# Six constant matmuls between the two sets of rank matmuls of a graph kernel's filter stage

### What does this kernel compute?

```python
def filter_layer(nodes, edges, edge_index, W1, b1, W2, b2):   # the first layer
    x = softplus(edges @ W1 + b1) - log(2)
    x = x @ W2 + b2
    msg = nodes[edge_index[1]] * x                 # nodes[dst], dst is sorted
    return segment_sum(msg, edge_index[0], num_segments=12500)   # by src, unsorted

h = maximum(layernorm(x), 0)
x = x + filter_layer(h, edge_attr_128, stack([src, dst]), W1, b1, W2, b2)
h = maximum(layernorm(x), 0)
x = x + rgcn(h, src, dst, edge_type_8, ...)       # second layer: two relational convolutions
```

### Which lines change?

In each step of the first part that has the `others` matmuls (251 of 252), six matmuls of a constant 128x128 bf16 tile by 384 columns of a constant bf16 tile follow them. They accumulate in the columns 128 to 511 of the ranks' bank, which nothing reads. They wait for nothing of their own and signal nothing.

```diff
         ranks = g.bank[6][:, 0:NBX]
+        unread = g.bank[6][:, P:]
+        FILL = 6
...
                         for j in range(TG):
                             nc.tensor.matmul(ranks, so.others[:, :], one_hot[s.slot(2, 3)][:, :, j], start=False, stop=True,
                                                    skip_group_check=True)
+                        for _ in range(FILL):
+                            nc.tensor.matmul(unread, g.ones3[:, :], g.bias3[:, 0:512 - P], start=False, stop=True, skip_group_check=True)
                     if s.live(2, NA):
                         need(pe, s_one, s.at(2) + 1)
                         for j in range(TG):
                             ins = nc.tensor.matmul(ranks, so.earlier[:, :], one_hot[s.slot(2, 2)][:, :, j], start=False, stop=True,
                                                    skip_group_check=True)
```

### What does the profiler show before the change?

How to read it: one execution, slowest core, us unless ns; L and a number is a source line. 1 busy time by engine, 2 the same in 40 slices (tenths; PEclk the granted TensorE clock), 3 DMA queues, 4 the chain that set the end, 5 groups by cost and what they waited for, 6 DMA issues and landing times. The chain is left out here.

```text
span 7048.6 us, 101994 instructions
## 1 busy us (share of the span) xinstructions
PE 5516.1 (78%) x28365; PEld 4081.9 (58%) x28365; DVE 3971.3 (56%) x10900; ACT 2095.5 (30%) x4143; POOL 5308.7 (75%) x5105
## 2 busy tenths in 40 slices
PE   5888888888888868788878787777677777777777
PEld 3444444567777757666656555555555555555555
DVE  7777777678888855555555555554333333333333
ACT  6777777644444433111111111111000000000000
POOL 4777777788888876777777777776777777777776
PEclk9999999999999987666666666666555555556666
DMA  6766676599999975222222222221222222222222
GB/s 176 183 180 185 181 183 165 154 183 192 193 192 189 188 152 168 58 58 58 58 58 58 57 58 58 58 58 50 57 59 59 59 58 58 59 58 59 59 59 52
DMA packets 816532, 748.55 MB, mean 106 GB/s; under 512 B 126421, under 2 KB 719249, under 8 KB 815637
## 3 DMA queue, kind: packets, MB, share of 16 engines
q1 hardware_dynamic: 578020, 401.11, 22.4%
q0 software_dynamic: 237296, 340.25, 21.5%
q10 hardware_dynamic: 630, 0.39, 0.0%
HBM read 574.58 MB, written 165.86 MB: 105 GB/s over the span
## 5 line engine op out<-in xcount | busy, mean ns | idle before, releaser
L2168 POOL DMA_INDIRECT got<-h_dram,etcol x3322 | 3224.9, 971 | 1049.4 <-issue 1013.4
L2291 DVE SCALAR_TENSOR_TENSOR hacc<-bank,hacc 128x256 f32 (+1 forms) x3322 | 1178.6, 355 | 2311.2 <-PE bank L2180 1189.4
L2180 PE MATMUL bank<-share,got 128*128 128x128 f32 x4436 | 1105.6, 401 | 599.5 <-DMA got<-h_dram,etcol 598.2
L2180 PEld LDWEIGHTS bank<-share,got 128*128 128x128 f32 x4436 | 930.9, 284 | 1034.4 <-DMA got<-h_dram,etcol 986.8
L1653 POOL DMA_INDIRECT msg_dram<-total,idx x1008 | 978.1, 970 | 330.1 <-issue 286.9
L1668 POOL DMA_INDIRECT acc_dram<-total,idx x653 | 1023.4, 1567 | 208.6 <-issue 199.8
L2233 ACT ACTIVATE hacc<-ones_f 128x2048 f32<-128x2048 f32 (+1 forms) x196 | 290.8, 1484 | 1899.4 <-DVE umade L2306 1899.4
L2207 PE MATMUL bank<-rcnt,chosen 7*128 7x512 f32 (+45 forms) x784 | 713.6, 1007 | 137.8 <-issue 126.5
L2180 PE MATMUL bank<-hot,got 128*128 128x128 f32 x2208 | 543.8, 397 | 290.4 <-DMA got<-h_dram,etcol 289.2
L2180 PEld LDWEIGHTS bank<-hot,got 128*128 128x128 f32 x2208 | 456.2, 280 | 505.8 <-DMA got<-h_dram,etcol 484.7
L2199 PE MATMUL bank<-wrel,umade 128*128 128x128 f32 x3136 | 700.1, 413 | 0.0
(11 more groups left out here) (273 smaller groups left out, 8674.0 us busy)
## 6 DMA issues: line engine op xcount, KB each, us to landing
edges<-in_edge_attr SPq DMA_DIRECT2D x415, 256.0 KB
unit<-msg_dram SPq DMA_DIRECT2D x616, 129.0 KB
got<-h_dram,etcol POOLq DMA_INDIRECT x3322
low<-rows_dram SPq DMA_DIRECT2D x164, 256.0 KB
win<-split_dram SPq DMA_DIRECT2D x416, 96.0 KB
low<-rows_dram SPq DMA_DIRECT2D x252, 128.0 KB
acc_dram<-zeros SPq DMA_DIRECT2D x200, 128.0 KB
made<-acc_dram SPq DMA_DIRECT2D x147, 128.0 KB, 3.3
```

Source lines behind the costliest of these rows:

```text
L2168: pool.indirect_dma_start(got[k][:, j, :], None, g.h_dram[which][:, :], bass.IndirectOffsetOnAxis(ap=source[:, c:c + 1], axis=0)).then_inc ...
L2180: ins = nc.tensor.matmul(columns[j][:, 0:P], got[k][:, j, :], equal, start=True, stop=True)
L2291: v.scalar_tensor_tensor(to, columns[j].rearrange("p (a n) -> p a n", n=NARROW), 1.0, to, ALU.mult, ALU.add).then_inc(s_sum, 1)
```

### How fast was the old version?

| what | value |
|---|---|
| median of the runs | 7042.04 us |
| profiled execution, its own time | 7050.26 us |
| span of the profiled execution | 7048.6 us |
| window 540 to 720 us: PE, DVE, ACT, POOL busy | 154.01, 131.42, 138.20, 137.01 of 180 us |
| same window, granted TensorE clock | 0.97 |
| window 400 to 900 us: ACT's three softplus passes, mean of one | 689, 630 and 630 ns |
| same window: DVE's reduction of the ranks (L1500), mean | 864 ns |
| same window: POOL's idle time in L1653 | 119.9 us, 113.1 of it "issue" |

### What was expected?

GpSimd's scatters bound the first part at 5.10 us a step; the fill, the three-engine round and late normalisation make steps about 5.3 us, adding 50 us over 251 steps: 7092 us, 8 in 10 between 7040 and 7165.

### Did it help?

Change in run time: +0.28%.

The kernel with the fill takes 7065.8 us (median of 12 runs, 7051.25 to 7070.91), against 7044.62 us (12 runs of the kernel before beside it): a ratio of 1.0028, 95% interval 1.0019 to 1.0037. It is slower by 21 us: the sign is the forecast one, the size less than half of the 50 us forecast. The profiled execution spans 7063.6 us, 15.0 more than before.

What follows compares the result with a forecast made beforehand.

Steps and rivals of the forecast that it cites:

- the sign: Whole kernel: slower with the fill; chances slower by over 0.2% 0.73, within 0.2% 0.17, faster by over 0.2% 0.10.
- GpSimd set the pace of the stage before: Filter stage, first part: GpSimd bounds at 5.10 us per four scatters; upstream could give back about 17 of 1,290 us.
- The fill's own price: TensorE, each step: a 384-column bf16 matmul takes 0.163 us, six take 0.98 us.
- TensorE's round of 4.19 us: TensorE, turning back to end of first layer: 4.19 us without a gap, 5.17 us with the fill.
- the sum: TensorE's 5.17 us is 0.07 over GpSimd's 5.10: 18 us over 251 steps if TensorE never waited.
- The round through three engines: TensorE, ScalarE, VectorE and handovers: 10.1 us spanning two steps, for which GpSimd takes 10.2, so TensorE will wait.
- the late normalisation's some 0.3 us a step: ScalarE and VectorE, first part: late normalisation adds some 0.3 us a step on each, partly in the three-engine round.
- Steps of about 5.3 us: First part, with the fill: steps of about 5.3 us, 0.2 more, giving 50 us over 251 steps.
- The way to the other side: Never-idle TensorE keeps full clock, fill fits its idle time, GpSimd loses fewer of 17 us: 7032 us; faster 0.10.

### Why the forecast had the sign right and the size wrong

The main cause: the six matmuls take 0.99 us of TensorE in each step and stand in the middle of a round, turning back on TensorE, first layer, softplus on ScalarE, product on VectorE, turning back. In three of eight steps, those with work of the late normalisation, the round then lasts 5.3 to 5.6 us, and the mean step is 5.14 us; 85 of the 91 steps over 5.2 us hold VectorE's work for the normalisation. GpSimd, which set the pace before, could make its step of four scatters in 5.04 to 5.10 us; now it waits for messages, 21.3 of 500 us where it was 1.2. It is shown by moving the same six matmuls behind the first layer, out of that way: 7046.9 us, the time of the kernel before (ratio 1.0001, 0.9992 to 1.001), with TensorE's short step still at 4.95 us. (The move also took them from the bank of the ranks to another, but VectorE's reading of the ranks lasts 557 ns before and with the change.) With the matmuls where the change has them the kernel takes 7065.8 us.

- The forecast had GpSimd set the pace of the stage before, so that nothing ahead of it can give back more than 17 us: right. Neither four matmuls in place of six (7045.6 us) nor the six moved behind the first layer (7046.9) made the kernel measurably faster than before (7045 to 7047), though TensorE idles less in both.
- The fill's own price, 0.98 us a step: right; the timeline has 0.99, and each matmul added between four, six and eight makes TensorE's shortest step 0.163 us longer. The Trainium skill, in "TensorE: Matmul & The Clock Gate", section "Wait — 56ns, not 53.3ns?", states a start-to-start time of the columns over 2.4 GHz and some 2.5 ns; an estimate by it for 384 columns is 162.5 ns. The traces agree.
- TensorE's round of 4.19 us without the fill and 5.17 with it: wrong, and too long by 0.22. It was read from the start of the turning back to the end of the first layer's row. That row lasts 1.02 us, and with the fill the next one starts 0.86 us after it, so 0.16 of the 0.22 is the tail in which the next row can start. From start to start the shortest steps of the kernel before are 3.97 us, and with the fill 4.95. So TensorE alone was not over GpSimd's 5.10, as the sum had it, but under it.
- The round through three engines, 10.1 us for two steps, and the late normalisation's some 0.3 us a step on top: right in kind, too much in size. The round without the normalisation takes two short steps, 9.9 us. The normalisation lengthens three steps in eight by 0.35 to 0.67 us, the mean by 0.19, from 4.95 to 5.14. With five kinds of its passes cut to 4 of 128 columns the fill costs 7.9 us instead of 21, though the intervals of the two medians overlap a little.
- Steps of about 5.3 us, 0.2 over GpSimd's 5.10, 50 us in all: this is the term that failed. Scatter to scatter, a step went from 5.10 to 5.14 us, 9.9 us over 251 steps. Two parts make it. GpSimd's gaps between these scatters grew from 307.1 to 327.2 us in sum. And its scatters got shorter, from 978.1 to 967.7 us, which gives back half of that. The forecast held GpSimd's 5.10 for fixed, but in it were 60 scatters of over 1.05 us; with the fill there are 5. Why they got fewer stays open.
- The sign was in part luck. Four matmuls cost nothing and six 21 us, so six stand just over the threshold, and the sum that put them over it had TensorE's round 0.22 us too long.
- The rest of the 15.0 us between the two profiled executions is 1.7 at the first scatter, 0.7 between the last scatter and the second part, and 2.7 behind it. These are of the size by which runs differ, and I don't explain them. The median of the runs moved by 21, the profiled one by 15, and runs of the kernel after range over 20 us. So of the 21 us only some 10 are traced to the pace of the scatters.
- The way to the other side, in which TensorE at its full clock wins time: the first half came, the second didn't. The granted clock from 540 to 720 us went from 0.97 to 1.00, so of its two levels, 1.2 and 2.4 GHz, the lower no longer shows, and steps of over 6 us on TensorE went from 33 to 2. The Trainium skill, same page, section "What's actually happening", says that activity releases the throttle; the trace agrees. But with the six moved and with four the clock was 1.00 as well, and the time stayed that of the kernel before: GpSimd had waited only 1.2 of 500 us for the messages, so TensorE's slow steps had cost next to nothing.

The cost is no share of each matmul: four cost 0 us, six 21, eight 67 to 69.

### What carries over to other kernels?

Idle time of an engine is room only as far as the round allows in which the engine stands. Read the round through all its engines, at the steps with the most side work, and set it against the pace of the engine that bounds. If work must be put in, put it behind the instruction whose result another engine waits for; here that decided between 21 us and none. And read a pipelined engine's step from start to start, not from a start to the end of a row.

### What did the runs show of the hardware?

Some of GpSimd's scatters are longer than the others, and how many differs from kernel to kernel. Of 1008 scatters, those of over 1.05 us, and the sum of all:

| kernel | over 1.05 us | sum, us |
|---|---|---|
| before | 60 | 978.1 |
| six matmuls behind the first layer | 59 | 977.9 |
| four matmuls | 36 | 973.6 |
| lighter normalisation, no fill | 30 | 971.7 |
| lighter normalisation, six matmuls | 10 | 968.5 |
| with the change | 5 | 967.7 |
| eight matmuls | 2 | 965.9 |

They are fewest where GpSimd waits for messages, but not only there: with the lighter normalisation and six matmuls it waits 3.9 of 500 us, and 10 are long. In the kernel before, VectorE's making of the one-hot from two SBUF inputs lies over 55% of the long scatters and over 23% of the others, and the normalisation's subtractions over 38% and 6%. The Trainium skill, in "GPSIMD Engine Reference", section "1. Specifications", says that GpSimd shares its SBUF interfaces with VectorE, with contention for instructions in a 2-port perf mode or with two SBUF inputs. These overlaps and the lower sums with the lighter normalisation agree with it. But VectorE's `to_edge`, whose only SBUF inputs are one tensor and one value per partition, lies over 57% and 24%, and no run took such an instruction away by itself, so the cause is argued, not shown.
